# Two loads of V issued ahead of the last store of V, and the first norm's chain in odd slots that have no scores

**Trace summary.** How to read it: one execution, slowest core, us unless ns; L and a number is a source line. 1 busy time by engine, 2 the same in 40 slices (tenths; PEclk the granted TensorE clock), 3 DMA queues, 4 the chain that set the end, 5 groups by cost and what they waited for, 6 DMA issues and landing times.

```text
span 3764.1 us, 144732 instructions
## 1 busy us (share of the span) xinstructions
PE 3551.3 (94%) x61812; PEld 3353.2 (89%) x61812; DVE 2581.6 (69%) x7799; ACT 2145.8 (57%) x4170; POOL 1776.5 (47%) x1518
## 2 busy tenths in 40 slices
PE   6989999899998999989999899998999989999899
PEld 6979989799897998979989799887998879998799
DVE  5687656876668665686656866568666686666865
ACT  3555655656556565565655656556565565654655
POOL 0067810678106771067800678006770167702676
PEclk9999999999999999999999999999999999998999
DMA  3332223322233222332233322333223332233321
GB/s 101 99 105 74 77 79 102 105 71 74 88 97 99 70 77 85 99 96 73 74 92 95 94 75 71 93 97 95 76 68 96 99 95 74 71 101 89 96 71 57
DMA packets 408940, 324.62 MB, mean 86 GB/s; under 512 B 27776, under 2 KB 387456, under 8 KB 408448
## 3 DMA queue, kind: packets, MB, share of 16 engines
q1 hardware_dynamic: 408448, 317.71, 28.6%
HBM read 212.75 MB, written 104.86 MB: 84 GB/s over the span
## 4 chain that ended last, share of the span: by engine, by line
PE 82%; DVE 9%; ACT 5%; issue 2%; DMA 1%; POOL 1%; SPq 0%; ACTq 0%; DVEq 0%; POOLq 0%
PE ps L559 44%; PE ps L691 16%; PE ps L595 5%; PE ps L583 5%; PE ps L624 5%; DVE probs L968 5%; PE ps L551 4%; PE ps L612 4%; ACT img L792 2%; ACT img L856 1%; DMA v_own<-v_rows 1%; POOL act_t L510 1%; DVE h_t L957 1%; ACT act_t L860 1%; DVE bn L891 0%
## 5 line engine op out<-in xcount | busy, mean ns | idle before, releaser
L968 DVE TENSOR_TENSOR probs<-ps,decay 80x800 f32<-80x800 f32 (+2 forms) x1024 | 960.2, 977 | 130.3 <-PE ps L612 69.5
L477 POOL COPY cols<-img 128x400 f32<-128x400 f32 x256 | 229.6, 901 | 1455.0 <-PE ps L559 1259.2
L510 POOL TENSOR_TENSOR act_t<-img,act_t 128x512 fp32r<-128x512 f32 x400 | 517.6, 1294 | 403.1 <-ACT act_t L860 384.6
L856 ACT ACTIVATE img<-ps,up_bias 128x256 f32<-128x256 f32 x800 | 332.1, 466 | 653.6 <-PE ps L559 653.6
L559 PE MATMUL ps<-h_t,w_qkv 128*128 128x256 f32 x4800 | 653.2, 289 | 10.2 <-DVE shared L977 7.7
L691 PE MATMUL ps<-w_down,act_t 128*128 128x256 f32 x4800 | 624.1, 286 | 27.7 <-POOL act_t L510 21.6
L691 PEld LDWEIGHTS ps<-w_down,act_t 128*128 128x128 f32 x4800 | 586.0, 191 | 41.5 <-ACT img L856 25.1
L559 PEld LDWEIGHTS ps<-h_t,w_qkv 128*128 128x128 f32 x4800 | 597.2, 192 | 24.7 <-issue 15.2
L559 PE MATMUL ps<-h_t,w_up 128*128 128x256 f32 x4800 | 616.1, 285 | 2.1 <-DVE h_t L957 1.9
L559 PEld LDWEIGHTS ps<-h_t,w_up 128*128 128x128 f32 x4800 | 596.1, 194 | 4.8 <-DVE h_t L957 4.8
L806 ACT ACTIVATE img<-ps,qk_bias 128x256 f32<-128x256 f32 x800 | 332.9, 467 | 277.0 <-PE ps L559 277.0
(11 more groups left out here) (75 smaller groups left out, 5176.5 us busy)
## 6 DMA issues: line engine op xcount, KB each, us to landing
v_own<-v_rows SPq DMA_DIRECT2D x432, 200.0 KB, 2.8
img<-in_x SPq DMA_DIRECT2D x232, 256.0 KB, 2.8
v_rows<-shared SPq DMA_DIRECT2D x400, 128.0 KB, 2.1
out<-img SPq DMA_DIRECT2D x200, 256.0 KB, 2.1
shared<-in_x SPq DMA_DIRECT2D x168, 256.0 KB, 3.0
shared<-v_rows SPq DMA_DIRECT2D x80, 200.0 KB, 2.5
img<-in_L_conv_ffn_w SPq DMA_DIRECT2D x2, 512.0 KB, 8.4
img<-in_L_conv_qkv_w SPq DMA_DIRECT2D x1, 768.0 KB, 6.5
```

Of the source, the lines that this page charges most:

```text
L477: pool.tensor_copy(by_line(cols[:, i % 2, j]), lines((q_img, k_img)[j], i)).then_inc(copied[ON_POOL], 1)
L510: pool.tensor_tensor(act_t[:, 1, ks], act_f[:, ks], act_t[:, 0, ks].bitcast(F32), ALU.subtract).then_inc(act_lo[half], 1)
L856: last = act.activation(act_f[:, k], rot[half][:, i * STRIP:(i + 1) * STRIP], ACT.Gelu, bias=up_bias[:, k:k + 1])
L968: dve.tensor_tensor(probs[:, i % 2, heads].rearrange("p e (l n) -> p e l n", l=LINES), ps[:H, first:last + 1, 0:CH].rearrange("p e (l n) - ...
```

**Starting point.**

| what | before |
|---|---|
| median of 3 runs | 3776.04 us (3772.89 to 3782.44) |
| profiled execution | 3765.91 us, its span 3764.1 us |
| mean granted clock of TensorE in it | 0.979 |
| TensorE matmul busy | 3551.3 us, 94% of the span |
| VectorE busy | 2581.6 us, 69% |
| ScalarE busy | 2145.8 us, 57% |
| GpSimd busy | 1776.5 us, 47% |
| chain that ended last | TensorE 82%, VectorE 9%, ScalarE 5%, DMA 1% |

**Computes.**

```python
residual = x
h = layer_norm(x, ln1_g, ln1_b)
q, k, v = jnp.split(h @ qkv_w + qkv_b, 3, axis=-1)
# retention, per head (8 heads of 32 channels), along columns of the image and along rows
qk_h = einsum('bnhwc,bnHwc->bnhHw', q, k) * decay_h
qk_w = einsum('bnhwc,bnhWc->bnhwW', q, k) * decay_w
h = (einsum('bnhHw,bnHwc->bnhwc', qk_h, v) + einsum('bnhwW,bnhWc->bnhwc', qk_w, v)) * 0.5
x = residual + (h @ proj_w + proj_b) * gamma
h = layer_norm(x, ln2_g, ln2_b)
h = gelu(h @ ffn_w1 + ffn_b1, approximate=False) @ ffn_w2 + ffn_b2
return x + h
```

**Change tried.** Chunks 13 and 14 (the ring's first two, whose lines end before the last strip) are now loaded in slot 25 ahead of the wait for the last staged strip of V and its two stores; chunk 15 stays behind them. The chain of a pair of strips now comes in the odd slot of its moments, where that slot has no chunk's scores: of the thirteen pairs, 0, 1, 2, 3, 6, 9 and 10 move.

```diff
@@ build
+    EARLY_LOADS = [i for i in range(RING_FIRST, CHUNKS) if last_strip_of(i) < STRIPS - 1]
@@ sync, a_slot
                     for u in pair_strips(p):
                         load_x1(b, u)
+                if s == STRIPS:
+                    for i in EARLY_LOADS:
+                        load_v(b, i)
                 if in_image(s - 1):
                     sp.wait_ge(v_staged, strip_no(b, s - 1) + 1)
@@ sync, image
                 for i in BETWEEN:
-                    load_v(b, i)
+                    if i not in EARLY_LOADS:
+                        load_v(b, i)
@@ vector
+            def chain_slot(p):
+
+                return 2 * p - 3 if 2 * p - 3 not in A_SCORES else 2 * p - 2
@@ vector, a_slot
                 if s % 2 and 0 <= (s + 3) // 2 < PAIRS1:
                     moments_first(b, (s + 3) // 2)
-                if s % 2 == 0 and (s + 2) // 2 < PAIRS1:
-                    chain_first(b, (s + 2) // 2)
+                p = (s + 3) // 2 if s % 2 else (s + 2) // 2
+                if 0 <= p < PAIRS1 and s == chain_slot(p):
+                    chain_first(b, p)
```

**After the run.** The edit saved 0.55% of the run time.

The kernel became faster by half a per cent: the median went from 3776.04 to 3757.12 us (five runs of each), a ratio of 0.9945 with a 95% interval of 0.9929 to 0.9961. That is 19 us by the medians (the ratio says 15 to 27); the forecast was 61.

A forecast was written before the change was run, and what follows sets the result against it. The prediction took VectorE and TensorE as both nearly full in the ring. From 3776 us it subtracted 14 for the wait and 47 for the clock, giving 3715 us, range 3692 to 3763.

The forecast's parts named there:

- nothing later takes this back: In the ring VectorE and TensorE are both nearly full, so the 14 us regained from the wait stay gained.
- the 14 us for the wait: At the ring's start, TensorE's wait for chunk 13's values: early loads return some 1.8 us an image, 14 us in all.
- the largest term, 47 us: Behind the ring-start waits: some 130 us at half clock, most drops expected to vanish, worth about 47 us.
- Without the 2 us of idleness only gaps of 0.3 to 0.7 us are left: At the ring's start: gaps of that size elsewhere in the ring pass at full clock, so most drops should vanish.
- The price of the half clock: TensorE does 264 matmuls in ten microseconds there against 416 at full clock, so ten low microseconds cost 3.7.
- 3761 us remains if the drops come anyway: At the ring's start: if the remaining gaps still trigger the clock drops, the time is about 3761 us.
- worth almost nothing: In the strips, the earlier chain: TensorE waits for normalised strips only 7.7 us in the whole span.
- The way to a slower end: Drops stay and the chain delays VectorE's staging of V, 0.5 us in seven slots an image: 28 us, 3789 us; slower 0.04.

**Why the prediction missed, and what the change did.**

The measured time is 3757 us, a gain of 0.55%; 3715 was forecast, with 3763 as the upper and 3692 as the lower end.

**Main cause of the gain: TensorE spent less time at half clock.** The early loads brought it: with them alone the kernel took 3756.41 us, 0.9938 of before (0.9917 to 0.9959), as much as the full change. They did remove the wait for the V of the ring's first chunk, chunk 13, which was 2.0 to 2.6 us in each of the eight images (16.8 us in the seven that the trace names so, 0.2 after). But they gave back no idle time. From the start of chunk 14's scores to the entry of TensorE's loop over the column chunks the eight images took 63.5 us before and 52.1 after; TensorE's idle time in it went from 21.2 to 23.0 us, and its busy time, for the same matmuls, from 42.3 to 29.1, because 36.5 us of this stretch were at half clock before and 4.8 after. The windows of this stretch in image 2 (length, busy by engine, granted clock, DMA share, GB/s), before and then after:

```profile
1117.96:1125.95 7.99, 5.49 (x160) 4.74 (x161) 4.44 (x5) 1.27 (x2) 0.00 (x0) 0.72 0.52 137
1117.08:1123.07 5.99, 3.64 (x160) 3.12 (x161) 4.94 (x5) 1.79 (x3) 0.00 (x0) 1.00 0.44 124
```

Over whole executions the half clock went from some 200 us (43 executions of before) to 134 (five of the full change). At 3.5 to 3.7 us for every ten these 66 us are worth 23 to 24 us. Less the 4.6 us by which TensorE's idle time grew over the whole trace (212.8 to 217.4), that is the gain of 19. Why the falls are shorter on average, beyond starting later, the runs don't show.

**Main cause of the shortfall: the stop moved, and the clock fell behind it again.** Two steps failed, and both on the same thing. The first is "nothing later takes this back", said of the 14 us for the wait. At the entry of its loop TensorE waits until its instructions have come; the loop starts 1.75 to 1.98 us behind the end of an instruction transfer, in all eight images, and with the wait on the load gone TensorE reaches that point sooner and stands there 1.9 to 3.2 us. The stops at the entry were 2.3 us in all before and are 19.3 after: 17 us, against some 15 that came back ahead of chunk 13's values. The second is the largest term, 47 us: "Without the 2 us of idleness only gaps of 0.3 to 0.7 us are left", so that the falls of the clock vanish. A larger gap was left, this stop, and the half clock follows it in all eight images: 109.4 us at the ring's starts in the trace, where the forecast had none of 130.

Four runs show that it is this idle time. Filled with three idle matmuls (2.8 us), the stop was followed by no half clock in any of the eight images and the kernel took 3734.85 us, 0.9891 of before, though the matmuls are pure extra work. With the same three matmuls some 5 us of work ahead of the loop, where stops of 1.1 to 2.3 us stayed, the clock fell in all eight and the kernel took 3769.98 us. With the loop entered four chunks later, the stop moved there in all images and a fall with it in seven of eight. With the three matmuls between the scores of chunks 13 and 14, where the stops shrank to 0.8 to 2.1 us, 40.9 us at half clock remained, in five images, and the time was 3745.63 us. What these runs leave open is whether three matmuls close ahead of the loop would also have helped without filling a stop.

**Why the stop was not seen before.** It was in the trace of the kernel before, in image 0, where the clock fell latest behind the wait:

```profile
200.01 1.64 PE L612 MATMUL ps<-cols 32*80 32x80 f32 x40 [1.44 <-DVE probs L968]
```

The later the clock fell there, the longer TensorE stood ahead of its loop. In image 0 it fell 1.4 us behind the start of chunk 13's values, and the stop was 1.44 us; in image 6 0.9 us behind, and 0.43. In the other six it fell before that start or within 0.3 us of it, and the stop was 0 to 0.35 us: TensorE took 1.6 us for what takes 0.9, and this slowness covered the transfer. The loop of before, too, starts 1.75 to 2.2 us behind the end of an instruction transfer. I read the row of image 1, where nothing showed, as proof that nothing was there. That is the error: a wait that is hidden under a slow stretch comes up when the stretch is taken away. With the moved chain alone it is the same, with a stop of 1.64 us in image 0, the one in which the clock fell latest, and none above 0.04 in the others.

**The wait on the load: 14 us were forecast.** The chunk's values start 0.45 us behind the scores of chunk 14, as the forecast had it, so the term was right for its place. It was lost again some 2.7 us of work later: over the whole stretch TensorE is idle 1.8 us longer than before.

**The price of the half clock held.** Some 158 us in the span, 130 of them at the ring's starts and 3.7 us lost per ten, were forecast. The trace of before has 161.1 and 126.2. The two traces of the full change and of the kernel with the stop filled give 3.5 per ten, and so do the executions of before and of the early loads alone on one chip. How much of the half clock would go was wrong: some 66 us of 200 went, and not 130 of 158. In the Trainium skill, "TensorE: Matmul & The Clock Gate", part 1, the gate is set "based on how busy the PE has been recently". The trace agrees: the clock is 1.00 up to a stop of 1.9 us or more and 0.50 from 1.2 us ahead of the stop's end to 1.3 us behind it.

**"3761 us remains if the drops come anyway."** The drops came in all eight images, and the time is 4 us off. But this is in part luck. The 3761 us are 3776 less 14 for the wait, and the wait's time did not come back; the gain came from shorter drops, which this alternative did not have. It deserved the larger weight all the same; the forecast put its centre where all drops vanish.

**The moved chain: "worth almost nothing".** It is. Alone it took 3772.85 us, 0.9981 of before (0.9959 to 1.0002). But the traces show it as a sum of parts that offset each other. It removed the sixteen waits of 0.48 us on normalised strips (7.7 us) and 3.7 us of the first image's wait (6.7 to 3.0 us). It added a wait of 2.05 us ahead of the w_up products at each of the seven passages to the next image (14.4 us), because the chain of the next image's first pair now comes in slot -3, between VectorE's moments and its h_t. VectorE in the passage to image 1, after:

```profile
479.40 0.38 DVE L901 BATCH_NORM_AGGREGATE mv<-bn 128x2 f32<-128x6 f32 x4
479.81 0.86 DVE L910 TENSOR_SCALAR var_eps<-mv 128x4 f32<-128x4 f32 x1
...
483.72 0.16 DVE L925 SCALAR_TENSOR_TENSOR shift<-mv,rstd 128x4 f32<-128x4 f32 x1
483.80 0.68 DVE L967 TENSOR_TENSOR h_t<-ps,h_t 128x512 fp32r<-128x512 f32 x1
```

By these parts it costs 3 us, and TensorE's idle time bears that out: 217.4 us in the full change against 214.7 with the early loads alone. The h_t comes 4 us behind the moments; in the trace of before it followed them at once (moments at 482.66, h_t at 483.06). The way to a slower end that the prediction named, VectorE late with the staging of V, did not come: TensorE's wait for it is 7.7 us in both traces. The chain did get in the way, but of another operation.

**What to carry to other kernels.**

Before the removal of a wait is priced, the next thing that could be late has to be looked for behind it: here the instruction transfer of a loop, invisible as long as the engine was slow. If a clock drop is part of the price, the forecast needs the longest idle time that will be left in that place, not only the one that goes. A loop entry on TensorE amid short matmuls is such a place; here three long matmuls right ahead of it covered it. And a gain is not yet explained when the wait that was removed is gone: idle and busy time of the stretch have to be added up, as here it was the busy time that shrank.

**What the runs showed of the hardware.**

- A loop entry cost TensorE 1.9 to 3.2 us at full clock, with its data ready; the start came 1.75 to 1.98 us behind the end of the 16 KB transfer. After four transfers the loop ran without further ones for some 60 us, which suggests that its body stayed on the chip.
- Small matmuls written out one after the other can outrun their instructions: stops of 0.4 to 1.5 us in the middle of a chunk, where 80 matmul records and their weight loads take 1.9 us. They end 1.2 to 1.6 us behind the end of a 16 KB transfer.
- Three useless matmuls of 2.8 us in an idle stretch made the kernel 0.54 points of the ratio faster (0.9945 to 0.9891), because TensorE kept its 2.4 GHz. Stops of 1.9 us and more at the loop's entry, left empty at full clock, were followed by half clock 27 times of 27 (the full change, the early loads alone, the later entry and the two runs with the three matmuls elsewhere). Of shorter ones some were and some were not, among them one of 1.45 us that was and one of 1.46 us that was not; a fixed limit can't be read from these runs.
- How long a fall lasts is not settled: at the same place in the ring it was 6.8 to 30.7 us over the images of before, of the full change and of the chain alone, and 3.4 to 23.9 us with the early loads alone.
